# Attention stages: loads issued by GpSimd, and half of each query operand written by ACT and VectorE instead of by transfer

## The chip, the cores and the metric

The kernel runs on one core of one Trainium2 chip. The metric is the device time of one execution in microseconds (us); the time given for a kernel is the median of its runs. A profiled execution is a further one, recorded by the hardware profiler, with its own time.

## The reference, cut to what matters

64 images of 3x128x128 become 64 tokens of width 192 each (4096 tokens), and pass through a first part with a feed-forward layer, attention, and the same feed-forward layer again, then through a second attention with layer norm, and a routed feed-forward layer with three experts. The change touches the two attentions alone. Both compute, for every image by itself, with 12 heads of 16:

```python
qkv = y @ qkv_w + qkv_b                       # q, k, v of 12 heads x 16
scores = einsum('bwqhd,bwkhd->bwhqk', q, k) * dh ** (-0.5)
a = softmax(scores, axis=-1)                  # 64 x 64 per image and head
o = einsum('bwhqk,bwkhd->bwqhd', a, v).reshape(B, N, D)
return o @ proj_w + proj_b                    # and then: x = o + residual
h = _layernorm(h + attention(h))              # the second attention only
```

## The kernel before, in words

`patch_stage`, `ff_stage`, `att_stage` (first attention), `ff_stage`, `att_stage` (second attention), `route_stage` and `moe_stage` run one after the other, with a barrier of all engines between them. Each stage writes out a program for each engine by hand; the engines meet at semaphores. Numbers of 32 bits are split into a high and a low image, and products are taken as high x high, high x low and low x high.

`att_stage` goes over `NT` = 8 tiles of 512 tokens (8 images). A tile has four slots `j` of 128 tokens (a pair of images), counted through as `n = 4 t + j`. A slot takes scores, softmax, products with values and, in the second attention, the output product, residual and layer norm of a pair of images, in a software pipeline over several slots.

What every engine does in a slot, in its program order:

- **TensorE** (`slot` under `@block.tensor`): in the second attention the image means; `scores` (L1146 to L1148, 9 products); the transpose of the normalised output `at_o` of an earlier pair (L1178, L1179); `project` of a later tile (L74 to L78; groups `j` = 1 and 2 of tile t+1 in slots 0 and 1, group 0 of tile t+2 in slot 3); `values` (L85 to L89) of tile t+1 in slot 2; the transposes of the softmax weights of the slot before (L1192); the subtraction of the row maxima (L1155); `values` of tile t in slot 0; the products of weights and values (L1212); the output product `at_pp`, to which the residual `at_res` is added as a product with an identity (L85 and following, L1236 to L1238 in the second attention).
- **ACT**: the high image of the transposed output (L965, L966), the high image of the projection (`project`, L924), the exponential (L972), its high part (L975), a copy of the transposed weights (L979), the value images (L933, L937, L941) and half of the value placement (L750).
- **VectorE**: in the second attention the residual sum, statistics and variance (L1038 to L1046); the row maxima (L1050); the low image of the transposed output (L1055, L1058); the normalised rows (L1074) or the low image of the output (L1067); the low image of the projection (L1019); a copy of the transposed weights (L1081); a value image (L1029); the reciprocal of the sums (L1089) and the normalised output `at_o` (L1094).
- **GpSimd** (`slot` under `@block.gpsimd`): the low part of the weights `at_el` (L875), the power -0.5 of the variance (L878), a value image (`second_rest`, L852), the other half of the value placement (`place_own`, L856, both images in slots 0 and 2), and the stores of results (L889, L894).
- **SP**: transfers alone.

The projection has three groups of 128 rows: group 0 holds keys of 8 heads, group 1 queries of 8 heads, group 2 keys and queries of the last 4 heads. ACT and VectorE write its two images to `ks`. From there SP places it in block form by transfers from one place of on-chip memory to another: keys to `kb` by `place_k` (8 transfers of 32 KB per call), queries to `q` by `place_q` (two of 128 KB per call, one for each image `i` of a pair). `q` has, for the 64 rows of each image, only the columns of that image filled, the others stay zero. In its half of the calls source and target lie on the same partitions.

For tile t, SP's `body` issues: the keys of group 0 of tile t+1 (`place_first`, 16 transfers), the load of `x` for tile t+2, the queries of group 1 (4 transfers), the keys and queries of group 2 (8 and 2 transfers; `place_rest`), then the residual of tile t (`load_res`). A wait in this queue holds up all that stands behind it. The scores of a tile's slot 0 wait for all its placements (`s_pl`). In the first tile GpSimd places group 2.

## Time and profile before

| | |
|---|---|
| median of 3 runs | 1143.62 us (1142.86 to 1149.32) |
| profiled execution | 1144.89 us, of which the span of instructions 1143.3 us |
| TensorE, busy in the span | 915.0 us (80%) |
| VectorE, ACT, GpSimd | 681.5 us (60%), 548.0 us (48%), 379.0 us (33%) |
| mean granted clock of TensorE | 0.905 of full speed |
| bytes moved by transfers | 172.86 MB |

The profile comes from one execution. PE is TensorE's products, PEld its weight loads, DVE is VectorE, POOL is GpSimd; SPq is the queue of SP. Busy time counts instructions that compute; an engine that waits is idle. The first attention lies from about 264 to 507 us of the span, the second from about 667 to 929.

### The profile page before, as it was taken

What the parts mean: (1) busy time and instruction counts of PE and PEld (TensorE: products, weight loads), DVE (VectorE), ACT (ScalarE), POOL (GpSimd) and SP (SyncE); (2) the same over time, 40 slices, a digit from 0 to 9 for tenths busy, and PEclk for the clock granted to TensorE, in tenths of its full rate; (3) what the DMA queues carried; (4) which work ended last, traced back from release to release, by engine and by line L of the source; (5) the groups of instructions that cost most, each with busy time, mean ns of one, the idle gap of its engine ahead of it and who ended that gap; (6) DMA issues with size and microseconds to landing.
All of it is one profiled execution on the core that took longest, in us unless ns stands there. A gap on an engine that the chain in (4) does not pass through costs nothing. (4 is left out here: it accounts for less than half of the span.)

```text
span 1143.3 us, 22352 instructions
## 1 busy us (share of the span) xinstructions
PE 915.0 (80%) x7162; PEld 789.6 (69%) x7162; DVE 681.5 (60%) x1587; ACT 548.0 (48%) x910; POOL 379.0 (33%) x398
## 2 busy tenths in 40 slices
PE   4894799964698999837999836899998844899991
PEld 4884588853587888726888625888888833788890
DVE  3996455531366676624666413676777742688883
ACT  3341333323477887813443225575776503655540
POOL 1342000013244555610212133465666610033333
PEclk9997799996899999977999967898999965999995
DMA  6342576425445556315557353454554004656641
GB/s 257 146 185 110 189 258 235 156 83 148 112 119 142 143 155 176 99 56 153 208 208 252 117 167 84 119 126 122 138 141 129 16 20 162 252 197 225 245 172 30
DMA packets 113611, 172.86 MB, mean 151 GB/s; under 512 B 61952, under 2 KB 71744, under 8 KB 108544
## 3 DMA queue, kind: packets, MB, share of 16 engines
q1 hardware_dynamic: 101888, 138.62, 39.3%
q0 software_dynamic: 11328, 33.11, 8.2%
q8 instruction: 39, 0.64, 0.2%
q14 instruction: 36, 0.29, 0.1%
q10 hardware_dynamic: 320, 0.20, 0.1%
HBM read 94.21 MB, written 40.85 MB: 118 GB/s over the span
## 5 line engine op out<-in xcount | busy, mean ns | idle before, releaser
L875 POOL TENSOR_TENSOR at_el<-at_ee,at_eh 128x768 f16<-128x768 f32 x64 | 105.5, 1649 | 166.8 <-ACT at_vt L941 123.0
L519 ACT ACTIVATE ff_g<-ff_hid,ff_bias 128x512 f32<-128x512 f32 x96 | 65.6, 689 | 146.9 <-PE ff_hid L78 146.9
L557 DVE CAST ff_gh<-ff_g 128x512 fp32r<-128x512 f32 x96 | 52.8, 550 | 95.9 <-ACT ff_g L519 95.4
L1050 DVE TENSOR_REDUCE at_mx<-at_sc 128x12 fp32r<-128x768 f32 x64 | 61.3, 957 | 47.1 <-PE at_sc L1148 45.8
L1146 PE MATMUL at_sc<-kb,q 128*128 128x256 f32 x192 | 62.2, 324 | 30.0 <-DMA q<-at_ks 23.6
L1212 PE MATMUL at_po<-vb,at_et 128*128 128x68 bf16 x1920 | 71.8, 195 | 11.1 <-DVE at_ot L1058 9.1
L1212 PEld LDWEIGHTS at_po<-vb,at_et 128*128 128x128 f16 x1920 | 64.7, 98 | 21.2 <-issue 18.3
L584 PE MATMUL ff_acc<-ff_gh,ff_wh 128*128 128x512 f32 x192 | 76.5, 398 | 0.2 <-DVE ff_gl L559 0.2
L586 PE MATMUL ff_acc<-ff_gl,ff_wh 128*128 128x512 f32 x192 | 76.1, 396 | 0.0
L585 PE MATMUL ff_acc<-ff_gh,ff_wl 128*128 128x512 f32 x192 | 75.6, 394 | 0.0
L856 POOL TENSOR_TENSOR vb<-at_vt,at_one 64x576 bf16<-64x576 bf16 x64 | 73.1, 1141 | 4.9 <-ACT at_vt L941 2.5
L972 ACT ACTIVATE at_ee<-at_sc 128x768 f32<-128x768 f32 x64 | 51.8, 810 | 44.4 <-PE at_sc L1155 44.2
L323 PE MATMUL pe_emb<-pe_wh,pe_xh 128*128 128x192 f32 x192 | 55.9, 291 | 21.4 <-DVE pe_wl L301 14.4
L1621 PE MATMUL mo_acc<-mo_w,mo_gh 128*128 128x384 f32 x240 | 69.5, 362 | 0.2 <-DVE mo_ya L1559 0.2
L559 DVE TENSOR_TENSOR ff_gl<-ff_g,ff_gh 128x512 fp32r<-128x512 f32 x96 | 66.5, 692 | 3.3
L1522 ACT ACTIVATE mo_g<-mo_hid,mo_w 128x512 f32<-128x512 f32 x60 | 41.1, 685 | 55.2 <-PE mo_hid L78 36.6
L74 PE MATMUL ff_hid<-ff_x,ff_wh 128*128 128x512 f32 x96 | 39.4, 411 | 30.8 <-DMA ff_x<-x 30.8
L1146 PEld LDWEIGHTS at_sc<-kb,q 128*128 128x128 f32 x192 | 38.9, 203 | 34.2 <-issue 25.3
L1433 POOL DMA_DIRECT2D out<-mo_out x76 | 40.6, 534 | 59.3 <-issue 47.7
L1622 PE MATMUL mo_acc<-mo_w,mo_gl 128*128 128x192 f32 x240 | 60.2, 251 | 0.0
L965 ACT ACTIVATE at_ot<-at_po,at_cols 128x128 fp32r<-128x128 f32 x64 | 23.5, 367 | 71.0 <-PE at_po L1179 70.6
L1148 PE MATMUL at_sc<-kb,q 128*128 128x256 f32 x192 | 57.1, 297 | 0.0
(271 smaller groups left out, 2917.9 us busy)
## 6 DMA issues: line engine op xcount, KB each, us to landing
mo_w<-expert_first SPq DMA_DIRECT2D x10, 1539.0 KB, 6.2
mo_w<-expert_second SPq DMA_DIRECT2D x10, 1248.0 KB, 8.4
pe_raw<-patches SPq DMA_DIRECT2D x8, 1536.0 KB, 6.6
ff_x<-x SPq DMA_DIRECT2D x16, 768.0 KB, 6.2
at_res<-x SPq DMA_DIRECT2D x16, 768.0 KB, 5.4
kb<-at_ks SPq DMA_DIRECT2D x368, 32.0 KB, 2.0
q<-at_ks SPq DMA_DIRECT2D x92, 128.0 KB, 5.1
x<-pe_out POOLq DMA_DIRECT2D x8, 768.0 KB, 3.9
```

Of the source, the lines that this page charges most:

```text
L519: nc.scalar.activation(g[:, n % HB], hid[n % HB][:], ACT.Gelu_apprx_tanh, bias=bias[:, f:f + 1]).then_inc(s_g, 1)
L559: nc.vector.tensor_tensor(gl[:, n % RING], g[:, n % HB], gh[:, n % RING].bitcast(F32), ALU.subtract).then_inc(s_gl, 1)
L584: nc.tensor.matmul(o, w2(wh, f, k), h, start=f == 0, stop=False)
L585: nc.tensor.matmul(o, w2(wl, f, k), h, start=False, stop=False)
L586: last = nc.tensor.matmul(o, w2(wh, f, k), l, start=False, stop=end)
L856: return lambda dst, src: nc.gpsimd.tensor_tensor(dst, src, ones, ALU.mult)
L875: nc.gpsimd.tensor_tensor(el[:, j % 2], ee[:, j % 2], eh[:, j % 2], ALU.subtract).then_inc(s_el, 1)
L1050: nc.vector.tensor_reduce(mx[:], s3, AX.X, ALU.max).then_inc(s_mx, 1)
L1146: nc.tensor.matmul(o_, qh, kh, start=g != 1, stop=False, skip_group_check=True)
L1212: last = nc.tensor.matmul(o_, et[:, j % 2, e, P * hp:P * hp + P], vb[:, uu, :, 3 * jj + v, hp], start=k == 0, stop=k == len(terms) - 1)
L1621: nc.tensor.matmul(o, h, both, start=f == 0, stop=False, skip_group_check=True)
L1622: last = nc.tensor.matmul(o[:, 0], l, both[:, 0], start=False, stop=f == NC - 1, skip_group_check=True)
```

## The change

The transfers of `x` for tiles 2 and on are issued by GpSimd in slot 0 of the tile that has just finished with that buffer, those of the residual for tiles 2 and on by GpSimd in slot 1 of their own tile; SP issues the residuals of tiles 0 and 1 behind the placements of tile 0. GpSimd places one image of the values in each slot, instead of two in slots 0 and 2. Of the two images of each query group, the one whose rows already lie on the right partitions is written by ACT (high) and VectorE (low) from the projection straight into `q`, ahead of the image in `ks`, from which the other is still placed by transfer: `place_q` issues one transfer instead of two. Per tile these are three more instructions of 64x256 on each of the two engines, two in slot 0 (group 1) and one in slot 1 (group 2).

```diff
-    PLACED = [16 * 16, 16 * 4, 16 * 10]
+    PLACED = [16 * 16, 16 * 2, 16 * 9]
...
         def place_q(eng, u, b, g, r, sem):
-            for i in range(2):
-                to = q[TOK * i:TOK * i + TOK, u, g].rearrange(...)[:, :, TOK * i:TOK * i + TOK]
-                src = ks[r:r + TOK, b, i].rearrange("p k (s n) -> p (k s) n", n=TOK)
-                eng.dma_start(to.bitcast(F32), src.bitcast(F32)).then_inc(sem, 16)
+            i = 1 - r // TOK
+            to = q[TOK * i:TOK * i + TOK, u, g].rearrange(...)[:, :, TOK * i:TOK * i + TOK]
+            src = ks[r:r + TOK, b, i].rearrange("p k (s n) -> p (k s) n", n=TOK)
+            eng.dma_start(to.bitcast(F32), src.bitcast(F32)).then_inc(sem, 16)
+
+        def queries_kept(t, u, j):
+            for i, g in ((), ((0, 0), (1, 1)), ((1, 2),))[j]:
+                r = slice(TOK * i, TOK * i + TOK)
+                src = projected(t, j)[r].rearrange("p (i s n) -> p i s n", i=2, n=TOK)[:, i]
+                yield r, src, *(q[r, u, g, k].rearrange("p (s n) -> p s n", n=P)[:, :, TOK * i:TOK * i + TOK] for k in range(2))
...
                 def body(t, u):
-                    if not (isinstance(t, int) and t >= NT - 1):
-                        place_first(t + 1, 1 - u)
-                    if not (isinstance(t, int) and t >= NT - 2):
-                        load_x(t + 2, u)
-                    if not (isinstance(t, int) and t >= NT - 1):
-                        place_rest(t + 1, 1 - u)
-                    load_res(t, u)
+                    place_first(t + 1, 1 - u)
+                    place_rest(t + 1, 1 - u)

                 place_first(0, 0)
                 place_rest(0, 0)
+                for k in range(2):
+                    sp.dma_start(res[:, k].bitcast(F32), state_res[:, :, k * TILE:k * TILE + TILE]).then_inc(s_res0[k], 16)
                 body(0, 0)
...
# GpSimd, slot(t, u, j)
+                    loads_x = j == 0 and not (isinstance(t, int) and t >= NT - 2)
+                    loads_res = j == 1 and not (isinstance(t, int) and not 2 <= t < NT)
                     if not (isinstance(t, int) and t >= NT):
                         pool.wait_ge(s_eh, n + 1)
                         need(pool, s_t, n - 1)
+                        if loads_x:
+                            pool.wait_ge(s_v, 2 * (t + 1))
+                        if loads_res:
+                            pool.wait_ge(s_pj, (t - 1) * (4 if normed else 2))
                         nc.gpsimd.tensor_tensor(el[:, j % 2], ee[:, j % 2], eh[:, j % 2], ALU.subtract).then_inc(s_el, 1)
...
+                    if value_kept(t, j):
+                        if j % 2 and normed and not (isinstance(n, int) and n < 4):
+                            pool.wait_ge(s_rt, n - 2)
+                        place_own(n, t, u, j // 2, j % 2)
+                    if loads_x:
+                        pool.dma_start(x[:, u].bitcast(F32), state_in[:, :, bass.ds((t + 2) * TILE, TILE)]).then_inc(s_xp[u], 16)
+                    if loads_res:
+                        pool.dma_start(res[:, u].bitcast(F32), state_res[:, :, bass.ds(t * TILE, TILE)]).then_inc(s_res[u], 16)
                     if value_of(t, j):
                         second_rest(*value_of(t, j))
-                    if value_before(t, j):
-                        tv, v = value_before(t, j)
-                        for i in range(2):
-                            if i == 1 and normed and not (isinstance(n, int) and n < 4):
-                                pool.wait_ge(s_rt, n - 2)
-                            place_own(n, tv, u, v, i)
...
# ACT, project(t, u, j)
+                    for r, src, hi, lo in queries_kept(t, u, j):
+                        nc.scalar.activation(hi, src, ACT.Identity, bias=cols[r, j:j + 1]).then_inc(s_qd, 1)
                     nc.scalar.activation(ks[:, j, :, 0], projected(t, j)[:]...).then_inc(s_qkh, 1)
...
# VectorE, project(t, u, j), behind the wait for s_qkh
+                    for r, src, hi, lo in queries_kept(t, u, j):
+                        nc.vector.scalar_tensor_tensor(out=lo, in0=src, scalar=cols[r, j:j + 1], in1=hi.bitcast(F32), op0=ALU.add,
+                                                       op1=ALU.subtract).then_inc(s_qd, 1)
                     nc.vector.scalar_tensor_tensor(out=ks[:, j, :, 1], ...).then_inc(s_qkl, 1)
...
# TensorE, scores of slot 0
+                        pe.wait_ge(s_qkl, 3 * t + 3)
```

`value_kept(t, j)` is true in tiles 1 to 7. TensorE waits for the first two loads of each kind at the semaphores of SP's issues, and for the others at those of GpSimd's.

## Rows read from the trace of the kernel before

**Rows 1.** Windows over the steady part of each attention, all engines: length, busy (instructions).

```profile
core 0: us, PE busy (x) PEld busy (x) DVE busy (x) ACT busy (x) POOL busy (x), PEclk, DMA share, GB/s
284.00:464.00 180.00, 160.50 (x1769) 138.02 (x1770) 109.77 (x227) 133.49 (x230) 88.96 (x71) 0.95 0.52 137
...
686.00:886.00 200.00, 176.84 (x1986) 161.18 (x1986) 135.74 (x361) 128.41 (x220) 112.77 (x114) 0.93 0.49 123
```

**Rows 2.** Waits of PE over the span: us in total, times, longest.

```profile
PE at_pp L85 <- DMA at_res<-x: 16.4, 7, 7.8
```

**Rows 3.** Timeline of PE: start, duration, instruction, idle before it and its releaser.

```profile
311.90 0.55 PE L1146 MATMUL at_sc<-kb,q 128*128 128x256 f32 x1 [5.20 <-DMA q<-at_ks]
...
365.45 0.43 PE L1146 MATMUL at_sc<-kb,q 128*128 128x256 f32 x1 [1.89 <-DMA q<-at_ks]
...
718.74 0.50 PE L85 MATMUL at_pp<-at_wh,at_ot 128*128 128x192 f32 x1 [7.84 <-DMA at_res<-x]
...
747.31 0.33 PE L85 MATMUL at_pp<-at_wh,at_ot 128*128 128x192 f32 x1 [1.28 <-DMA at_res<-x]
...
775.40 0.53 PE L85 MATMUL at_pp<-at_wh,at_ot 128*128 128x192 f32 x1 [2.79 <-DMA at_res<-x]
```

**Rows 4.** Windows around and behind those waits, columns as in rows 1.

```profile
312.00:318.00 6.00, 6.00 (x29) 5.15 (x30) 2.17 (x4) 1.30 (x3) 0.00 (x0) 0.51 0.53 173
365.00:370.00 5.00, 4.55 (x24) 3.96 (x25) 2.20 (x4) 0.78 (x3) 0.00 (x0) 0.66 0.67 203
718.00:724.00 6.00, 5.26 (x22) 5.06 (x23) 2.19 (x7) 0.61 (x2) 1.46 (x2) 0.50 0.22 54
746.00:754.00 8.00, 6.72 (x73) 6.28 (x73) 5.92 (x16) 4.37 (x8) 4.45 (x6) 1.00 0.33 93
776.00:782.00 6.00, 6.00 (x26) 5.65 (x26) 2.65 (x8) 0.61 (x2) 1.98 (x3) 0.50 0.25 65
884.00:892.00 8.00, 7.80 (x45) 7.61 (x46) 3.55 (x10) 1.37 (x3) 3.13 (x4) 0.57 0.18 66
```

**Rows 5.** Timeline of SP's queue, placements of tile 1, first attention.

```profile
300.52 7.79 SPq L758 DMA_DIRECT2D kb<-at_ks  x8
308.35 1.33 SPq L765 DMA_DIRECT2D q<-at_ks  x2
```

**Rows 6.** Instruction groups by line, whole span: busy us, mean ns of one, idle before.

```profile
L856 POOL TENSOR_TENSOR vb<-at_vt,at_one 64x576 bf16<-64x576 bf16 x64 | 73.1, 1141 | 4.9 <-ACT at_vt L941 2.5
...
L1019 DVE SCALAR_TENSOR_TENSOR at_ks<-at_pq,at_cols,at_ks 128x512 fp32r<-128x512 f32 x46 | 34.4, 748 | 25.0 <-ACT at_ks L924 24.6
...
L924 ACT ACTIVATE at_ks<-at_pq,at_cols 128x512 fp32r<-128x512 f32 x46 | 31.4, 683 | 27.4 <-PE at_pq L78 27.2
...
L965 ACT ACTIVATE at_ot<-at_po,at_cols 128x128 fp32r<-128x128 f32 x64 | 23.5, 367 | 71.0 <-PE at_po L1179 70.6
...
L1055 DVE SCALAR_TENSOR_TENSOR at_ot<-at_po,at_cols,at_ot 128x128 fp32r<-128x128 f32 x64 | 22.3, 349 | 26.5 <-ACT at_ot L966 25.2
```

**Rows 7.** Timeline of DVE, image of tile 1's first keys, first attention.

```profile
286.08 0.75 DVE L1019 SCALAR_TENSOR_TENSOR at_ks<-at_pq,at_cols,at_ks 128x512 fp32r<-128x512 f32 x1 [4.29 <-ACT at_ks L924]
```

**Rows 8.** GpSimd's stores at one line: ns min/median/max of an issue, then landing.

```profile
L894 POOL DMA_DIRECT2D x<-at_out x8: 718/720/749, 350.5 to 507.3; - x8
...
DMA to landing us min/median/max: 3.9/5.6/8.4
```

**Rows 9.** Timelines of ACT, DVE and PE, tile 5 of the first attention.

```profile
418.84 0.69 ACT L924 ACTIVATE at_ks<-at_pq,at_cols 128x512 fp32r<-128x512 f32 x1 [0.62 <-PE at_pq L78]
...
421.87 0.23 DVE L1089 RECIPROCAL at_rs<-at_po 128x12 f32<-128x12 f32 x1 [0.73 <-PE at_po L1212]
...
422.94 0.33 PE L1178 MATMUL at_po<-at_idf,at_o 128*128 128x128 f32 x1
...
428.54 0.33 PE L1178 MATMUL at_po<-at_idf,at_o 128*128 128x128 f32 x1 [0.30 <-DVE at_o L1094]
```

**Rows 10.** Timelines of POOL and PE, tile 4 of the second attention.

```profile
820.71 0.56 POOL L878 TENSOR_TENSOR at_rstd<-at_ve,at_half 128x1 f32<-128x1 f32 x1
...
822.66 1.11 PE L1212 MATMUL at_po<-vb,at_et 128*128 128x68 bf16 x30
```

More of the change, by code:

```diff
@@ L653, in att_stage @@
         s_w = m.sems("w_loaded", 4)
-        s_x, s_res = m.sems("x_loaded", 2), m.sems("res_loaded", 2)
+        s_x, s_res0 = m.sems("x_loaded", 2), m.sems("first_res_loaded", 2)
+        s_xp, s_res = m.sems("x_loaded_by_pool", 2), m.sems("res_loaded_by_pool", 2)
         s_one, s_pl, s_pre = m.sem("one"), m.sems("kq_placed", 3), m.sem("preloaded")
-        s_qk, s_qkh, s_qkl = m.sem("qk"), m.sem("qk_hi"), m.sem("qk_lo")
+        s_qk, s_qkh, s_qkl, s_qd = m.sem("qk"), m.sem("qk_hi"), m.sem("qk_lo"), m.sem("queries_kept")
         s_v, s_va, s_vr, s_vb2, s_vr2, s_vc, s_vpa, s_vpp = (m.sem(n) for n in
@@ L716, in value_of, with value_kept @@
             return None
+        def value_kept(t, j):
+            return not (isinstance(t, int) and not 1 <= t < NT)
         def value_before(t, j):
@@ L761, in place_q @@
         def place_q(eng, u, b, g, r, sem):
-            for i in range(2):
-                to = q[TOK * i:TOK * i + TOK, u, g].rearrange("p k (s n) -> p (k s) n", n=P)[:, :, TOK * i:TOK * i + TOK]
-                src = ks[r:r + TOK, b, i].rearrange("p k (s n) -> p (k s) n", n=TOK)
-                eng.dma_start(to.bitcast(F32), src.bitcast(F32)).then_inc(sem, 16)
+            i = 1 - r // TOK
+            to = q[TOK * i:TOK * i + TOK, u, g].rearrange("p k (s n) -> p (k s) n", n=P)[:, :, TOK * i:TOK * i + TOK]
+            src = ks[r:r + TOK, b, i].rearrange("p k (s n) -> p (k s) n", n=TOK)
[5 more added lines that the diff above has]
+                yield r, src, *(q[r, u, g, k].rearrange("p (s n) -> p s n", n=P)[:, :, TOK * i:TOK * i + TOK] for k in range(2))
         with nc.Block() as block:
@@ L805, in place_rest @@
                         place_q(sp, u, 2, 2, TOK, s_pl[2])
-                def load_x(t, u):
-                    sp.wait_ge(s_v, 2 * (t - 1))
-                    sp.dma_start(x[:, u].bitcast(F32), state_in[:, :, bass.ds(t * TILE, TILE)]).then_inc(s_x[u], 16)
-                def load_res(t, u):
-                    need(sp, s_pj, (t - 1) * (4 if normed else 2))
-                    sp.dma_start(res[:, u].bitcast(F32), state_res[:, :, bass.ds(t * TILE, TILE)]).then_inc(s_res[u], 16)
-                def body(t, u):
-                    if not (isinstance(t, int) and t >= NT - 1):
-                        place_first(t + 1, 1 - u)
-                    if not (isinstance(t, int) and t >= NT - 2):
-                        load_x(t + 2, u)
-                    if not (isinstance(t, int) and t >= NT - 1):
-                        place_rest(t + 1, 1 - u)
-                    load_res(t, u)
+                def body(t, u):
+                    place_first(t + 1, 1 - u)
+                    place_rest(t + 1, 1 - u)
                 place_first(0, 0)
                 place_rest(0, 0)
+                for k in range(2):
+                    sp.dma_start(res[:, k].bitcast(F32), state_res[:, :, k * TILE:k * TILE + TILE]).then_inc(s_res0[k], 16)
                 body(0, 0)
@@ L833, in _ @@
                 body(6, 0)
-                body(7, 1)
                 if preload:
@@ L1117, in project @@
                     xs = (x[:, u, 0], x[:, u, 1], x[:, u, 2])
-                    if j == 0:
-                        need(pe, s_x[u], 8 * (t - u) + 16)
+                    if j == 0 and isinstance(t, int) and t < 2:
+                        pe.wait_ge(s_x[u], 16)
+                    elif j == 0:
+                        pe.wait_ge(s_xp[u], 8 * (t - u))
                     first = isinstance(t, int) and t == 0
@@ L1124, in project, with residual_loaded @@
                     product_fm(nc, to, WK, slice(P * j, P * j + P), tuple(by_image(k) for k in xs)).then_inc(s_qk, 1)
+                def residual_loaded(t, u):
+                    if isinstance(t, int) and t < 2:
+                        pe.wait_ge(s_res0[u], 16)
+                    else:
+                        pe.wait_ge(s_res[u], 8 * (t - u))
                 def values(t, u, v):
@@ L1219, in slot @@
                         if a == 0:
-                            need(pe, s_res[uu], 8 * (t - 1 - uu) + 16)
+                            residual_loaded(t - 1, uu)
                         product_fm(nc, pp[:], WO, slice(P * a, P * a + P), (ot[:, uu, 0], ot[:, uu, 1], ot[:, uu, 2]), last=False)
@@ L1233, in slot @@
                             if j == 3:
-                                need(pe, s_res[uu], 8 * (t - uu) + 16)
+                                residual_loaded(t, uu)
                             product_tm(nc, pp[:, 0:D], tuple(ot[:, uu, k, at] for k in range(3)), WO, slice(0, D), last=False)
```

## Prediction

> **What bounds the kernel now.** I first read the busy shares over the attention stages, the only code that changes. In the steady part of the first stage TensorE is busy 160.5 of 180 us, in the second 176.8 of 200 [rows 1]. ACT and VectorE follow with 61 to 74% of the time. So TensorE's own order of work sets the pace, and time can come only from where it stands still, or from where its clock is low. The waits of TensorE's instructions name one repeated wait: the second stage's output product waits seven times for the residual, 16.4 us in all [rows 2]. The timeline gives each wait its place [rows 3]: in the first stage the first scores of tile 1 wait 5.20 us for the queries, those of tile 3 1.89 us; in the second stage the residual of tile 0 is 7.84 us late, that of tile 1 1.28, of tile 2 2.79, and the other four, of 0.69 to 1.84 (tile 6), make up the sum. The windows then show what follows a wait [rows 4]: after those of 5.20, 1.89, 7.84, 2.79 and 1.84 us the granted clock is about half (1.2 instead of 2.4 GHz) for some 3 to 6 us; after the one of 1.28 us it stays at 1.00. The queue of SP says why the data come late [rows 5]: 8 issues of keys take 7.79 us there, two of queries 1.33, and only behind them the residual is issued. By the code SP issues 30 placements and two loads for a tile, some 21 us of issuing in a tile of 25 to 30 us.
>
> **What is removed.** Per tile SP loses three of six query transfers and both loads. At 0.66 us an issue (1.33 us for two) that is 5 x 0.66 = 3.3 us.
>
> First stage, start of tile 1. Three things change. (1) The startup chain gets longer: queries of tile 0 and 1 are now written by ACT and VectorE ahead of the plain images. Costs of such a 64x256 write come from the slopes [rows 6]: ACT 367 ns at 128 columns and 683 at 512, hence 367 + 128 x 0.823 = 472 ns; VectorE 349 and 748, hence 482 ns. GpSimd starts its first transfers behind them, saves one query issue, and reaches its first value step about 0.65 us later; by that the image of tile 1's first keys, on VectorE at 286.08 [rows 7], which releases SP, is 0.65 us later too. Then the query writes of slots 0 and 1 push the first two exponentials, together about 1.7 us (two ACT and two VectorE writes, partly beside TensorE). TensorE so reaches the scores of tile 1, without their wait, at 311.90 - 5.20 + 1.7 = 308.4. (2) SP starts 0.65 us late and loses one load (0.66) and three query issues (2.0) ahead of them, so the last query lands at 311.90 + 0.65 - 2.66 = 309.9, and up to 2 us earlier if the 8 key issues, 0.97 us each while the load is on the same queue, fall back to 0.66. I take 308.9: 3.0 us saved. (3) The wait that is left is short, so the low clock of 312 to 318 goes: 6 x (1 - 0.51) = 2.9. Together 5.9. The two early residual loads that SP issues here lie in its idle time before 286.
>
> First stage, tile 3. 3.3 us less of SP's work, against a wait of 1.89: it goes, and with it the low clock, 5 x (1 - 0.66) = 1.7. Together 3.6.
>
> Second stage, tile 0 to 1. The residual is on chip from the start. TensorE would reach the product at 718.74 - 7.84 + 1.7 = 712.6, needs 1.1 us for it at full clock (2.0 as it was), and starts the scores at 713.8 instead of 720.5; by the sum above the queries are there at 711 to 713. 6.7 us, plus 3.5 us at half clock behind it, 1.7: 8.4.
>
> Second stage, the other six waits. GpSimd issues the residual in slot 1 of its own tile, two slots (some 12 us) ahead of its use. GpSimd's stores of the same size land 3.9 to 8.4 us after their issue, 5.6 in the median [rows 8]. 16.4 - 7.84 = 8.6 us go, and the two falls of the clock, 6 x 0.50 + 8 x 0.43 = 6.4.
>
> Sum of the gains: 5.9 + 3.6 + 8.4 + 8.6 + 6.4 = 32.9 us.
>
> **What is added on ACT and VectorE.** For tiles 1 to 6 of each stage (tile 7 makes no queries for a next one, tile 0 is counted): two writes in slot 0, one in slot 1, on both engines. I walk through tile 5 of the first stage [rows 9]. In slot 0 the ACT image, which starts at 418.84 now, comes 0.75 us later (back-to-back ACT instructions overlap by 0.1) and ends at 420.28; exp starts 0.4 later. VectorE waits for that signal, writes 2 x 0.5 us, and its own image begins at 421.37 instead of 419.93. Queued behind it on VectorE are the copy of the transposed weights, the reciprocal and the normalised output, of which the reciprocal starts at 421.87 now. VectorE had 0.73 us of idle there, so the output ends at 423.75 instead of 422.88. TensorE's transpose of it stands at 422.94 and has no slack: it waits 0.87 us. In slot 1 the same repeats: one ACT write behind a product that is itself 0.9 late, ACT image done at 426.56, VectorE's at 427.87, output at 430.1 instead of 428.49, and the transpose that stands at 428.54, already waiting 0.30, moves to 430.15. So 1.6 us per tile, nothing of which is won back in slots 2 and 3, where TensorE is dense: 6 x 1.6 = 9.6 us. The bounds of this term are 0 (if the engines have more room than this tile shows; not below, since what the writes save is among the gains) and 2.6 a tile (all six writes one behind the other: 3 x 0.38 + 3 x 0.5). I take the walk, since its rows are those of the place itself.
>
> Second stage, tile 4. In slot 0 the output product and the image means stand between the products with values and the scores, some 1.4 us, so the normalised output, 0.87 us later, is still in time. In slot 1 it ends at 820.75 instead of 819.38, and behind it on VectorE stand the residual sum, the statistics and the row maxima of slot 2. The variance is 1.4 us later; GpSimd waits for it at 820.71 [rows 10], then at 822.0, and since the change moves the second half of the value placement (1.14 us [rows 6]) behind this wait, the placement ends at 823.75. The product that stands at 822.66 needs it, and VectorE's last write too, which comes at about the same time: 1.15 us per tile, 6.9 in all, bounds 0 and 2.6 again.
>
> **What is moved to GpSimd.** The nearest rows for an issue are its eight stores of the same 768 KB, 720 ns each [rows 8]; there are 12 loads per stage. In slot 0 the freed second placement (1.14 us) pays for them; in slot 1 placement and load come ahead of the value step, which ACT needs a slot later. An earlier low part of the weights would be a gain, but TensorE hardly waits for it in tiles 1 to 6, so I count none. The new waits ahead of the low part of the weights cost nothing: values of slot 0 are finished before the ACT step that GpSimd already awaits there, and the product counted for the residual lies a tile back. In the second stage the stores of rows now go behind a load in the same queue; two slots later VectorE waits for such a store already by up to 0.5 us. Between 0 and 0.8 us on 12 slots, with slack on VectorE behind it: I take 0.
>
> The Trainium skill speaks against this part: "DMA: Bandwidth & Descriptors", section "SWDGE vs HWDGE vs iDMA", has plain transfers on SP or ACT, since GpSimd writes descriptors to on-chip memory, where VectorE can lock it out; "SBUF — State Buffer", section "A bandwidth-pool intuition that's wrong", gives 3100 ns for such a transfer beside a VectorE copy, against 620 alone. An estimate from that page would be 24 x 2.5 = 60 us of GpSimd time. The eight stores ran beside VectorE's work at 718 to 749 ns each [rows 8], so the trace does not bear it out.
>
> **The sum.** 32.9 - 9.6 - 6.9 = 16.4 us gained. The profiled execution took 1144.9 us, 1.6 more than its span and 1.3 (0.1%) more than the median of the runs. 1144.9 - 16.4 = 1128.5.
>
> **The rivals.** *The engines have room.* If VectorE's and ACT's writes fall into their idle time, only the gains are left: 1144.9 - 32.9 = 1112. For it: both engines idle a third of the stages. Against: the walk finds no slack at the two transposes, in every tile of the first stage. *The loads do not come earlier in effect.* If the residual still ends last in the second stage (a GpSimd held up in slot 1, or the transfer slow among the placements), the 8.6 and 6.4 stay lost: 1144.9 - 17.9 + 16.5 = 1143.5, no change. The same time results if the added writes cost twice the walk, near their bounds of 2.6. For it: GpSimd's slot 1 in the second stage now holds some 5.5 us of about 6.3. Against: the two slots of lead, and the landing of 8.4 us at most. The Trainium skill's rule on GpSimd's transfers ("DMA: Bandwidth & Descriptors", "SWDGE vs HWDGE vs iDMA") would lead here too. *The new waits cost the clock, and the kernel gets slower.* Place: the two transposes per tile of the first stage and the product with values in slot 2 of the second. Price: a fall costs about 2.9 us, 12 tiles make 35: 1163. It decides where the new waits get as long as that of 1.89 us [rows 3], after which the clock fell; after 1.28 us it held [rows 4], and mine are 0.9 to 1.2 long, but two in one tile.
>
> **How the numbers follow.** Forecast 0.55, its own range 1121 to 1136; room 0.15; no gain from the loads or double cost 0.22; clock 0.08. The range of 8 in 10 goes from 1110, just below the first rival, to 1146, just above the second, and leaves out the third and the far tails of the others. A measurement of this kernel tells about 1% from no change, here 11.4 us, so faster means below 1132.2: four fifths of the forecast's share and the first rival, 0.59. Slower means above 1155: 0.08. The rest, 0.33, is within 1%.
>
> **What would show it.** No wait of the output product for the residual; no wait of tile 3's scores for queries; new waits of the transposes for the normalised output of 0.9 and about 1 us in slots 1 and 2 of the first stage; second-stage waits of the value product for the placement; granted clock 1.00 from tile 1 to 6 in both stages; POOL issues of loads near 0.72 us. I am wrong if the loads land after their use, if the transposes do not wait, or if the clock falls in each tile.

## Result, and the profile after

| | before | after |
|---|---|---|
| median of 4 runs each, us | 1145.05 | 1132.30 |
| lowest and highest, us | 1142.86, 1149.32 | 1130.09, 1134.65 |
| profiled execution: time, span, us | 1144.9, 1143.3 | 1134.04, 1132.5 |
| first attention, us | 241.15 | 242.58 |
| second attention, us | 261.59 | 247.05 |

The ratio is 0.9884, with an interval of 0.9845 to 0.9924: some 13 us faster by the medians and 10.8 by the spans, where 16.4 were forecast. The two lower lines run from the first projection's first product to the last output product (first attention) or the last image means (second), read from the timeline of TensorE. The whole gain lies in the second attention. The first is 1.4 us longer; the forecast for it was close to no change (9.5 us won, 9.6 lost).

The steady windows of the kernel after, with the columns of [rows 1]:

```profile
284.00:464.00 180.00, 156.19 (x1762) 135.02 (x1762) 118.98 (x247) 143.51 (x251) 96.56 (x82) 0.96 0.44 122
686.00:886.00 200.00, 185.37 (x2143) 168.19 (x2144) 154.40 (x415) 149.51 (x261) 132.19 (x136) 0.95 0.39 107
```

In the second attention TensorE is busy 185 of 200 us instead of 177, with 8% more of its instructions in the same stretch, and all the other engines do more too. In the first it is less busy than before, 156 of 180: time moved from waits for SP's transfers to waits for VectorE. TensorE's waits by releaser say so (us in all, times, longest):

```profile
PE at_po L1198 <- DVE at_o L1105: 15.0, 15, 1.2
PE at_sc L1166 <- issue: 11.1, 2, 5.7
...
PE at_po L1232 <- DVE at_ot L1069: 7.9, 11, 1.6
...
PE at_po L1232 <- POOL vb L854: 6.1, 9, 2.1
```

The residual's row of [rows 2], 16.4 us, is gone, and no scores of tiles 1 to 7 wait for queries. The first row is the transposes that wait for the normalised output (before: 8 times, 4.0 us in all), the second the first scores of tile 0 in each attention, which stand in the startups (before: 8.66 and 7.90 us, put down to queries), and the last one the products that wait for the split placement; that row is new. The timeline of TensorE, with the scores of tile 1 in each attention and the two transposes of one tile in the first:

```profile
310.43 0.36 PE L1166 MATMUL at_sc<-kb,q 128*128 128x256 f32 x1
...
395.58 0.33 PE L1198 MATMUL at_po<-at_idf,at_o 128*128 128x128 f32 x1 [0.89 <-DVE at_o L1105]
...
401.91 0.33 PE L1198 MATMUL at_po<-at_idf,at_o 128*128 128x128 f32 x1 [1.21 <-DVE at_o L1105]
...
717.24 0.31 PE L1166 MATMUL at_sc<-kb,q 128*128 128x256 f32 x1
```

The row of 310.43 answers to that of 311.90 in [rows 3]: no wait, and yet only 1.5 us earlier. The pair of 0.89 and 1.21 us comes back in tiles 2 to 5 of the first attention (0.71 and 1.12 in tiles 1 and 6). Windows at the places of [rows 4], one over the end of the second attention, and two long ones, from the first row maxima of tile 1 to those of tile 7 in the first attention and on to 886 in the second:

```profile
310.00:316.00 6.00, 5.95 (x74) 5.21 (x71) 4.16 (x10) 5.35 (x11) 2.54 (x2) 1.00 0.19 46
...
718.00:724.00 6.00, 6.00 (x76) 5.56 (x74) 5.01 (x14) 4.95 (x10) 2.43 (x3) 1.00 0.22 54
...
776.00:782.00 6.00, 6.00 (x75) 5.43 (x73) 5.46 (x15) 5.56 (x11) 4.96 (x6) 1.00 0.32 75
884.00:892.00 8.00, 7.39 (x86) 6.61 (x85) 6.42 (x21) 5.84 (x11) 7.03 (x7) 1.00 0.29 89
900.00:908.00 8.00, 6.44 (x80) 6.17 (x80) 4.26 (x15) 0.62 (x2) 1.67 (x3) 0.72 0.08 27
...
311.78:466.00 154.22, 137.55 (x1604) 119.86 (x1605) 107.26 (x226) 127.96 (x229) 89.80 (x76) 1.00 0.44 123
718.90:886.00 167.10, 162.10 (x1957) 148.28 (x1956) 140.22 (x387) 129.75 (x230) 119.36 (x127) 1.00 0.37 105
```

The granted clock, 0.50 to 0.57 there before, is 1.00 after: with the long waits the falls to the lower of its two levels (1.2 instead of 2.4 GHz) are gone too. The 0.96 and 0.95 of the first two windows of this section come from the startups, within which both windows begin. Of the rows here only that at 900, near the end of the stage, shows a fall. Ahead of it stands a wait that was not foreseen; its chain, from the timelines of GpSimd, VectorE and TensorE in the last tile:

```profile
887.99 0.82 POOL L890 DMA_DIRECT2D at_res<-x  x1 [0.30 <-POOL vb L854]
...
889.75 0.58 POOL L895 DMA_DIRECT2D h<-at_out  x1
...
894.84 0.38 DVE L1085 TENSOR_SCALAR at_out<-at_y,at_mv,at_rstd 128x192 f32<-128x192 f32 x1 [1.53 <-DMA h<-at_out]
...
897.88 0.57 POOL L882 TENSOR_TENSOR at_rstd<-at_ve,at_half 128x1 f32<-128x1 f32 x1 [0.93 <-DVE at_ve L1057]
...
899.92 1.76 PE L1232 MATMUL at_po<-vb,at_et 128*128 128x68 bf16 x30 [2.07 <-POOL vb L854]
```

A store of rows, 96 KB, is issued 1.8 us behind a residual load of 768 KB in GpSimd's queue. VectorE waits for it 1.53 us, 5.1 us after its issue; the statistics, the variance, the placement behind it and the product follow one another. It is the longest of six such waits, 4.8 us in all.

Two places outside the tiles also grew. The first rows below are the kernel before (startup scores of slots 1 and 2 of the first attention on TensorE; GpSimd's first instruction of the stage behind it):

```profile
292.29 0.39 PE L1146 MATMUL at_sc<-kb,q 128*128 128x256 f32 x1 [2.26 <-ACT at_ee L972]
...
297.07 0.39 PE L1146 MATMUL at_sc<-kb,q 128*128 128x256 f32 x1 [0.90 <-ACT at_ee L972]
...
514.12 0.09 POOL L476 MEMSET ff_el<- 1x1 f32 x1 [6.12 <-POOLq L102]
```

The same after:

```profile
294.00 0.58 PE L1166 MATMUL at_sc<-kb,q 128*128 128x256 f32 x1 [3.25 <-ACT at_ee L980]
...
300.88 0.39 PE L1166 MATMUL at_sc<-kb,q 128*128 128x256 f32 x1 [0.90 <-ACT at_ee L980]
...
516.41 0.09 POOL L476 MEMSET ff_el<- 1x1 f32 x1 [7.07 <-POOLq L102]
```

The scores of slot 1 are 1.7 us later and those of slot 2, 3.8. And the gap at the end of the attention stage, while its semaphores are cleared, is 7.07 instead of 6.12 us; behind the second attention TensorE's gap grew in the same way, from 6.28 to 7.23.

The loads themselves behave as their neighbours did [rows 8]: 12 residual loads at 0.82 us an issue, landing after 4.8 to 7.7 us (5.6 in the median), two slots ahead of their use.

### The profile page after: what moved, and what is told of

Same layout as the page of the kernel before. It is cut to its first block and busy times, and to the rows that moved or that the text cites. A ratio compares the mean times of both kernels' runs of the same rounds, so it can differ in the third digit from the quotient of the medians.

```text
span 1132.5 us, 22401 instructions
## 1 busy us (share of the span) xinstructions
PE 912.1 (81%) x7162; PEld 785.4 (69%) x7162; DVE 701.5 (62%) x1635; ACT 571.2 (50%) x958; POOL 397.7 (35%) x420
## 5 line engine op out<-in xcount | busy, mean ns | idle before, releaser
L1166 PE MATMUL at_sc<-kb,q 128*128 128x256 f32 x192 | 60.9, 317 | 19.4 <-issue 11.1
L323 PE MATMUL pe_emb<-pe_wh,pe_xh 128*128 128x192 f32 x192 | 56.8, 296 | 20.4 <-DVE pe_wl L301 14.5
L324 PE MATMUL pe_emb<-pe_wl,pe_xh 128*128 128x192 f32 x192 | 55.9, 291 | 0.0
L325 PE MATMUL pe_emb<-pe_wh,pe_xl 128*128 128x192 f32 x192 | 55.8, 291 | 0.0
L1168 PE MATMUL at_sc<-kb,q 128*128 128x256 f32 x192 | 55.7, 290 | 0.0
```

Source lines behind the costliest of these rows:

```text
L1166: nc.tensor.matmul(o_, qh, kh, start=g != 1, stop=False, skip_group_check=True)
```

## Experiments

Ratios are to the kernel before, timed on the same chip. Lengths are those of the two attentions, in us, measured as in the table above, in one profile of each kernel.

| kernel | median, us | ratio [interval] | first | second |
|---|---|---|---|---|
| before | 1145.05 | 1 | 241.15 | 261.59 |
| the change | 1132.30 | 0.9884 [0.9845, 0.9924] | 242.58 | 247.05 |
| loads alone | 1124.21 | 0.9844 [0.9804, 0.9884] | 236.37 | 242.13 |
| queries alone | 1129.40 | 0.9879 [0.9840, 0.9918] | 242.72 | 244.64 |
| loads, placement split | 1125.88 | 0.9840 [0.9782, 0.9898] | 235.09 | 248.23 |
| the change, placement unsplit | 1130.03 | 0.9886 [0.9849, 0.9924] | 242.64 | 243.41 |
| the change, loads behind the store | 1129.27 | 0.9866 [0.9837, 0.9895] | 242.78 | 243.02 |
| the change, low images last | 1134.15 | 0.9916 [0.9886, 0.9945] | 238.26 | 251.52 |
| loads behind the store, split in the first stage alone | 1118.13 | 0.9770 [0.9742, 0.9797] | 234.83 | 240.32 |
| that, and the queries written | 1129.32 | 0.9877 [0.9860, 0.9895] | 241.86 | 244.91 |
| the fastest, one semaphore less | 1119.90 | 0.9788 [0.9767, 0.9808] | 234.56 | 238.75 |
| before, spare semaphores | 1143.74 | 1.0003 [0.9982, 1.0023] | 239.62 | 264.29 |

The last two rows tell how far such lengths differ by themselves, since their work in the attentions is that of another row: 0.3 and 1.6 us against the fastest kernel, 1.5 and 2.7 us against the kernel before. Smaller differences of length are not told apart from none.

**Which half brings the gain.** The change holds two ways of taking issues from SP. *Loads alone*: GpSimd begins the loads, all queries go by transfer, the value placement stays as it was.

```diff
-            for i, g in ((), ((0, 0), (1, 1)), ((1, 2),))[j]:
+            for i, g in ((), (), ())[j]:
...
-                    if value_kept(t, j):
...
+                    if value_before(t, j):
+                        tv, v = value_before(t, j)
+                        for i in range(2):
+                            ...
+                            place_own(n, tv, u, v, i)
```

> Only the loads move to GpSimd; all six query transfers of a tile stay with SP, ACT and VectorE write no queries, GpSimd places both images of the values in slots 0 and 2 as before. Theory (the loads bring the gain, the added writes are pure cost): the residual waits of the second attention and the clock falls behind them go (about 8.5 + 8.5 + 6.5 us), SP gets two issues shorter per tile, which takes most of the query waits of the first attention with it (8 to 9 us); no new waits for the normalised output. 1144 - 30 = about 1114, ratio 0.974. Rival (SP's queue needs the three fewer query transfers): the first attention gains nothing, tile 1 and tile 3 still wait for queries with a clock fall behind, and GpSimd is late in slot 0 with two placements and a load: 1126 to 1130, ratio 0.985 or above.

*Queries alone*: the kernel before, with the queries' writes and the three transfers less.

```diff
-    PLACED = [16 * 16, 16 * 4, 16 * 10]
+    PLACED = [16 * 16, 16 * 2, 16 * 9]
...
+                    for r, src, hi, lo in queries_kept(t, u, j):
+                        nc.scalar.activation(hi, src, ACT.Identity, bias=cols[r, j:j + 1]).then_inc(s_qd, 1)
```

> Only the query writes of ACT and VectorE with three fewer transfers per tile; SP still issues both loads, GpSimd's program is as before. Theory (a shorter SP queue also brings the residual earlier, the writes cost 1.2 to 1.5 us per tile in the first attention and up to 0.6 in the second): the waits for the residual shrink by the 2 us of issuing that now stand no longer ahead of it, to zero in most tiles, but tile 0 of the second attention still waits 4 to 6 us; 1133 to 1140, ratio 0.99 to 0.997. Rival (only moving the loads helps): the residual waits stay as they were, the writes cost 8 to 12 us: 1152 or more, ratio above 1.006.

The loads alone win 18.3 us by the medians of that chip, the queries alone 13.1, about as much as the change. The ratio of the loads alone lies below that of the change, though their intervals meet; both attentions are shorter, by 6.2 and 4.9 us. TensorE's waits of the second kernel:

```profile
PE at_po L1191 <- DVE at_o L1106: 14.2, 14, 1.2
...
PE at_pp L85 <- DMA at_res<-x: 3.2, 3, 1.4
```

With the loads still on SP, three query transfers less a tile cut the residual's 16.4 us to 3.2. So either half alone makes SP's queue nearly short enough, and their gains overlap: together they would be 31 us if they added, and are 13. That issues count, and not bytes, is shown for the loads alone, which move as much as before (172.85 MB); the queries alone also move 6.3 MB less, which is not separated. The loads alone fell some 10 us short of what was expected of them, in part since GpSimd in slot 0 of the first attention now holds two placements and a load:

```profile
PE at_pt L1213 <- POOL at_el L879: 11.2, 18, 1.6
```

The low part of the weights is up to 1.6 us late, 18 times (14 times and 7.3 us before). That is what the split placement is good for: with it the row is 6.2 us and 14 times. But these are 3.9 us more than before, not 10. VectorE also waits 13.6 us in all, 3.2 at most, for stores of rows that stand behind a load in GpSimd's queue; how much of that reaches TensorE is not shown.

**The placement.** *Loads, placement split*: the loads alone, with the changed kernel's split. *The change, placement unsplit*: its opposite.

```diff
 (the change, placement unsplit)
-                    if value_kept(t, j):
-                        ...
-                        place_own(n, t, u, j // 2, j % 2)
+                    if value_before(t, j):
+                        tv, v = value_before(t, j)
+                        for i in range(2):
+                            ...
+                            place_own(n, tv, u, v, i)
```

> As the run with the loads alone, with GpSimd's value placement spread over all four slots as in the change. Theory: the second placement of slot 1 stands behind the wait for the variance, so the products with values of slot 2 in the second attention wait for it. Without VectorE's added writes the variance is not late, so the wait is 0 to 0.3 us per tile instead of 0.58, and the tail of tile 7 keeps its 2 us: 1 to 4 us slower than the loads alone. Rival (spreading frees GpSimd in slot 0 for the loads): 1 to 3 us faster than the loads alone.

> The changed kernel with GpSimd's placement of both images back in slots 0 and 2. Theory: the waits of the products for the placement (0.58 us in each of tiles 1 to 6, 2.07 in the last tile) go: 3 to 6 us faster than the changed kernel, 1127 to 1130, ratio 0.983 to 0.987; the waits for the normalised output in the first attention (0.89 and 1.21 us) stay. Rival (the waits were VectorE's last low image, which comes at the same time): VectorE becomes the releaser, no change against the changed kernel.

In the first attention the split wins 1.3 us over the loads alone, less than two profiles of one kernel differ, and nothing in the change. In the second the stage is 6.1 us longer with it beside the loads, and 3.6 us in the change, where all waits of TensorE for the placement (eight there, 5.9 us) vanish without it. The first of these is not the placement's. The loads with the split:

```profile
PE at_sc L1184 <- DVE at_out L1085: 5.8, 4, 1.9
...
PE at_po L1231 <- POOL vb L854: 1.6, 3, 1.1
```

The placement keeps TensorE waiting for 1.6 us in all; what waits longer are the image means, for VectorE's rows, and VectorE waits for stores (14.2 us in all). Nor do the waits of 0.58 to 0.61 us give back their length in the change: without them tiles 1 to 7 of the second attention take 0.7 us less, and 2.5 of the 3.6 us lie in the last tile, of which more below. The ratios, taken on different chips, do not tell the change with and without the split apart (0.9886 and 0.9884), so the expectation of a faster kernel was missed.

**The end of the second attention.** The loads as the last step of their slot, behind the store of rows.

```diff
                         pool.dma_start(hidden[bass.ds((n - 4) * P, P), :], out[:, j % 2]).then_inc(s_st[j % 2], 16)
+                    if loads_x:
+                        pool.dma_start(x[:, u].bitcast(F32), ...).then_inc(s_xp[u], 16)
+                    if loads_res:
+                        pool.dma_start(res[:, u].bitcast(F32), ...).then_inc(s_res[u], 16)
```

> The changed kernel, with GpSimd's two loads issued as the last step of their slots, behind the store of the rows, instead of ahead of the value step. Theory: the wait of 2.07 us of the product with values in the last tile comes from a store that is queued right behind a load of the residual: VectorE waits 1.53 us for the store's end, and the statistics, the placement and the product follow. Then both waits go, the second stage is 1 to 3 us shorter (244 to 246 instead of 247.05 us), ratio 0.986 to 0.988. Rival: the placement is late there because of the variance alone; then the wait stays at about 2 us and the ratio at 0.988.

TensorE and VectorE at the same place:

```profile
898.25 1.09 PE L1232 MATMUL at_po<-vb,at_et 128*128 128x68 bf16 x30 [1.11 <-POOL vb L854]
```

```profile
892.63 0.65 DVE L1085 TENSOR_SCALAR at_out<-at_y,at_mv,at_rstd 128x192 f32<-128x192 f32 x1
```

VectorE's wait for the store is gone, and so are the other five. No such wait stands in any of the four kernels with the loads behind the store, against 4.8 to 14.2 us in the five with the loads ahead of it. The second attention is 4.0 us shorter, 2.8 of that in its last tile. The product's wait for the placement only halves: 1.11 us are left with no store ahead of them. So the theory explains about half of that wait. What is left is not its rival's, as GpSimd's timeline shows:

```profile
894.60 1.63 POOL L879 TENSOR_TENSOR at_el<-at_ee,at_eh 128x768 f16<-128x768 f32 x1 [0.87 <-ACT at_eh L983]
...
896.20 0.57 POOL L882 TENSOR_TENSOR at_rstd<-at_ve,at_half 128x1 f32<-128x1 f32 x1
```

The power no longer waits for the variance; it stands behind the low part of the weights, which waited for ACT, and the placement follows it. Nor is the length of the last tile a measure of the store alone. The windows from 24 to 28 us behind its first row maxima, in the change, with the loads behind the store, in the fastest kernel with the queries written and in that with one semaphore less:

```profile
898.38:902.38 4.00, 2.46 (x34) 2.49 (x35) 2.43 (x6) 0.31 (x1) 1.81 (x3) 0.71 0.07 25
```

```profile
897.66:901.66 4.00, 2.76 (x44) 2.49 (x44) 2.90 (x10) 0.93 (x3) 0.94 (x2) 1.00 0.07 25
```

```profile
893.52:897.52 4.00, 4.00 (x52) 4.00 (x49) 1.94 (x6) 0.80 (x1) 0.81 (x2) 0.61 0.07 25
```

```profile
887.06:891.06 4.00, 3.22 (x56) 2.92 (x53) 3.01 (x11) 1.42 (x3) 0.92 (x3) 1.00 0.07 25
```

In the last two TensorE's waits of over 0.4 us in the last tile are the same to 0.01 us, and yet it takes 42.29 us in one and 39.42 in the other: the clock fell earlier. So of the 2.8 us the store accounts for the 0.96 of the wait. Most of the rest is that the work from this product to the next transposes took 4.35 instead of 2.75 us, at the lower clock in the change and at full clock without the store's wait; whether the longer wait made the clock fall is not shown.

**The end of both stages.** Twenty semaphores more in each attention of the kernel before, and, in the fastest kernel, one less.

```diff
+        m.sems("spare", 20)
```

> The kernel before with 20 semaphores more in each attention stage, which nothing waits for or adds to. Theory: what grew at the end of both stages (TensorE stands idle 7.23 us ahead of the stage behind, 6.28 before) is the stage's clearing of its semaphores, 0.95 us for 5 more, 0.19 us each. Then 20 make 3.8 us a stage: the idle time is 10.1 us, the kernel 7.6 us longer, ratio 1.0066. Rival: the end of the stage waits for a queue of GpSimd or SP that the change made later; then the idle time stays at 6.3 us and the ratio at 1.000.

```diff
-        s_xp, s_res = m.sems("x_loaded_by_pool", 2), m.sems("res_loaded_by_pool", 2)
+        s_xp, s_res = m.sem("x_loaded_by_pool"), m.sems("res_loaded_by_pool", 2)
```

> The fastest kernel so far, with one semaphore instead of two for the inputs that GpSimd loads. Theory: the longer idle time at the end of both stages (7.1 us instead of 6.25 for GpSimd in the first) grows by each semaphore on which GpSimd's own transfers count, four of them, 0.22 us each; then it is 6.9 us here. Rival: it comes with GpSimd's loads or its longer code, whatever they count on; then it stays at 7.1 us. The time stays within 0.1% of the fastest kernel, ratio 0.976 to 0.978, by either.

GpSimd's row behind the first attention, with the spares and with one less:

```profile
510.60 0.09 POOL L476 MEMSET ff_el<- 1x1 f32 x1 [6.25 <-POOLq L102]
```

```profile
509.01 0.09 POOL L476 MEMSET ff_el<- 1x1 f32 x1 [7.14 <-POOLq L102]
```

Both theories on semaphores fell: 20 more add 0.13 us (ratio 1.0003, 0.9982 to 1.0023), and one less among those that GpSimd's transfers count on takes nothing away (ratio 0.9788, 0.9767 to 0.9808). The gap is 7.07 to 7.34 us in each kernel in which GpSimd begins the loads and 6.12 to 6.34 in each in which SP does, so it comes with them; by what way stays open.

**The transposes of the first attention.** VectorE's low images moved from ahead of the transposed weights' copy to the slot's end.

```diff
-                    if project_of(t, u, j):
-                        project(*project_of(t, u, j))
                     if not (isinstance(n, int) and not 1 <= n < LASTS + 1):
                         dve.wait_ge(s_t, n)
...
+                    if project_of(t, u, j):
+                        project(*project_of(t, u, j))
```

> The changed kernel, with VectorE's writes of the low images (queries and plain image) moved from ahead of the copy of the transposed weights to the end of the slot, behind the normalised output. Theory: in the first stage the transposes wait 0.89 and 1.21 us a tile only because the normalised output is queued on VectorE behind those writes. Then these waits go, the tiles take 24.6 to 25 us instead of 25.7 and the first stage about 236 us instead of 242.6; the keys' transfers leave some 1.5 us later, with slack from tile 2 on; 1125 us, ratio 0.982 to 0.985. Rival: the time of the engines is what counts, not the order: then the row maxima of the next slot, now behind the writes, are late, exponentials and their transposes wait by as much, and the ratio is 0.988 or more.

```profile
PE at_pq L74 <- DVE at_ks L1030: 14.1, 11, 2.5
...
PE at_po L1232 <- POOL vb L854: 5.8, 13, 1.7
...
PE at_po L1198 <- DVE at_o L1103: 2.7, 3, 1.1
```

The order on VectorE was indeed what the transposes waited for: 15.0 us became 2.7. But the next projection now waits for the low image (14.1 us instead of 6.1), 1.37 us in each of tiles 1 to 6 of the first attention. These tiles take 25.0 to 25.7 us instead of 25.6 to 25.8, and with a start and a tail that are 0.4 and 1.2 us shorter the stage wins 4.3 us. The second attention got 4.5 us longer; its products wait eight times for the placement, as in the change, and 4.9 us in all instead of 5.9, and what made it longer stays open. The ratio, 0.9916, is the rival's. The rival was right in kind: the writes' time counts wherever they stand, though what was late is the projection, not the row maxima.

**The writes by themselves.** *Loads behind the store, split in the first stage alone* puts together what had won: the loads by GpSimd, behind the store, the split where it helps, all queries by transfer.

```diff
-                    if value_kept(t, j):
+                    if not normed and value_kept(t, j):
                         ...
                         place_own(n, t, u, j // 2, j % 2)
+                    if normed and value_before(t, j):
+                        ... (both placements, as before)
```

> The loads by GpSimd and the queries by transfer, as in the run of the loads alone; value placement split over two slots in the first stage only, both parts in one slot in the second, the loads behind the store, one semaphore less. Theory: each part keeps what it won alone: 235.1 us for the first stage (the loads with the split placement), 241 to 242 us for the second (the loads with the placement unsplit), so 1121 to 1123 us, ratio 0.980 to 0.983. Rival: with the load behind the store and the value step the residual or the input lands late again, waits of over 1 us come back, and the ratio is 0.985 or more.

*That, and the queries written* is the same kernel with the queries of the change.

```diff
-            for i, g in ((), (), ())[j]:
+            for i, g in ((), ((0, 0), (1, 1)), ((1, 2),))[j]:
```

> The fastest kernel so far (loads by GpSimd behind the store, value placement split in the first stage alone), and in it the queries by ACT and VectorE again instead of by transfer. Theory: once the loads have left SP the query writes win nothing and cost their place in VectorE's order: the transposes wait 0.89 and 1.21 us a tile again, the first stage takes 242 to 243 us instead of 234.8, the second 241 to 243 instead of 240.3; 1128 us, ratio 0.984 to 0.988. Rival: the split placement and the order of loads and store made the fastest kernel fast, and the query writes cost no more than what they save on SP: ratio 0.976 to 0.980.

The first is the fastest kernel of the study, 2.3% under the one before, beyond its expectation. The waits of the first and of the second:

```profile
PE at_sc L1171 <- DMA q<-at_ks: 18.9, 4, 8.4
...
PE at_sc L1171 <- DMA kb<-at_ks: 5.1, 3, 2.5
...
PE at_po L1203 <- DVE at_o L1111: 4.0, 8, 1.1
```

```profile
PE at_po L1204 <- DVE at_o L1111: 14.2, 14, 1.2
```

The waits for queries of the first row are, but for 1.72 and 0.62 us in tiles 3 and 5 of the first attention, those of the two startups, which stood there before the change too. The second row is the scores of tile 1 in each attention (2.48 and 1.64 us) and of tile 6 in the first (0.98), which wait for keys. The writes cost 11.2 us between the two kernels, by medians of two chips, and 9.4 against the kernel with one semaphore less, timed on the same chip: 7.0 in the first attention, where the transposes wait again, and 4.6 in the second: 1.2 in its start, 1.8 in its tiles and 1.6 in its last tile, whose length hangs on the clock, as shown above.

What they cost a tile is read where no transfer is late. The first row maxima of tiles 1 and 2 in the first attention, on VectorE, without and with the writes:

```profile
310.67 0.96 DVE L1067 TENSOR_REDUCE at_mx<-at_sc 128x12 fp32r<-128x768 f32 x1 [2.50 <-PE at_sc L1173]
...
334.77 0.96 DVE L1067 TENSOR_REDUCE at_mx<-at_sc 128x12 fp32r<-128x768 f32 x1 [0.53 <-PE at_sc L1173]
```

```profile
309.89 0.96 DVE L1067 TENSOR_REDUCE at_mx<-at_sc 128x12 fp32r<-128x768 f32 x1
...
335.66 0.96 DVE L1067 TENSOR_REDUCE at_mx<-at_sc 128x12 fp32r<-128x768 f32 x1 [0.53 <-PE at_sc L1174]
```

That is 24.10 and 25.77 us; tiles 3 and 6 give 24.16 and 25.73, 24.08 and 25.54. So the writes cost 1.5 to 1.7 us in such a tile. Tiles 2, 4 and 5 take 25.1 to 26.3 us without the writes, as behind them the scores wait for SP's queries or keys (1.72, 0.62 and 0.98 us), and 25.7 to 25.8 with them.

## Why the prediction held, point by point

**The gains of the second attention.** Right in mechanism and close in size. Its start was to win 8.4 us. Measured by the first row maxima of each tile on VectorE, the startup is 1.1 us longer and tile 0 to 1 takes 25.44 instead of 32.94, so 6.4. Tiles 1 to 7 were to win 8.6 + 6.4 and lose 6.9, 8.1 net; they took 155.5 instead of 166.0 us, 10.6, less 2.4 given back in the tail, so 8.2. That this is so near to 8.1 is luck in part: the placement cost less than was counted, and the tail was not counted. The stage as a whole: 14.5 won where 16.5 were forecast.

**The split placement.** The mechanism was right, the size not: 1.15 us a tile were forecast, and the wait is 0.58 to 0.61 in tiles 1 to 6. Taking the split away gave 3.6 us, not 6.9, and only 0.7 of it in tiles 1 to 7, so without them other waits take most of their place there.

**The writes of the first attention.** Forecast: 0.87 and about 1 us at the two transposes, 1.6 a tile, 9.6 in all. Seen: 0.89 and 1.21 us. Beside the loads with the same placement and no writes the stage is 242.58 - 235.09 = 7.5 us longer, and 7.0 in the pair of kernels at the end. But in the tiles of that pair in which no transfer is late it is 1.5 to 1.7 us a tile. So the walk through one tile found the right two instructions and the right price; the stage differs by less than 9.6 us because without the writes SP is still late ahead of some tiles.

**The start of tile 1, first attention.** Here a term was mis-sized. The wait and the low clock went as forecast, but the query writes push the scores of slots 1 and 2 by 1.7 and 3.8 us, where I took 1.7 for both slots together: both slots hold writes. TensorE is ready at 311.90 - 5.20 + 3.8 = 310.5, and starts at 310.43; the forecast was 308.9. The queries come in time, so it is the writes and no longer SP that set this start. From the first projection to the row maxima of tile 1 the stage won 2.3 us, not 5.9. Tile 3, with the wait of 1.89 us, went from 27.55 to 25.80; with the cost of 1.6 us in it that is 3.4 won, 3.6 forecast. Both waits are those of one profile: with the spare semaphores, in the same work, that of tile 1 is 3.61 us, and the other stands at tile 4 (1.62 us).

**Costs taken as nothing.** The stores of rows behind a load in one queue: I gave them up to 0.8 us an occurrence, took 0 and counted on slack on VectorE. That VectorE waited for such stores by up to 0.5 us in the kernel before was misread; its waits say 1.8:

```profile
DVE at_out L1074 <- DMA h<-at_out: 3.0, 3, 1.8
```

In the steady tiles of the change VectorE waits five times, 0.46 to 0.96 us, and tiles 1 to 7 are 1.2 us longer than without these waits, no more than two profiles of one kernel differ. In the last tile there was no slack: of the 2.07 us on TensorE 0.96 went with VectorE's 1.53. The longer end of both stages, 0.95 us each, is in no step of the prediction.

**The rivals.** The engines have no room: the waits at the transposes are there. The loads came early enough: no residual wait is left. The clock did not fall in each tile: it is 1.00 in the two long windows over tiles 1 to 6 of both attentions, so waits of 0.9 and 1.2 us in one tile did not bring it down, as that of 1.28 us had not [rows 4]. The length of a wait does not decide it by itself, as the rival took it to: in the loads alone the clock was 0.50 some 3 us behind a wait of 1.21 us (image means, tile 2 of the second attention), and in the fastest kernel it stayed 1.00 behind one of 2.48 us (scores of tile 1, first attention). The loads' issue on GpSimd was to be near 0.72 us and was 0.82. The Trainium skill's "SBUF — State Buffer" ("A bandwidth-pool intuition that's wrong") gives 3.1 us for such a transfer beside a VectorE copy; no run here shows that price, with VectorE busy 66 and 77% of the first two windows above.

**The sum.** In the profiled executions: 1.4 us lost in the first attention, 14.5 won in the second, 1.2 lost between the two, 1.3 behind the second (0.95 us each of these at the stages' ends), and 0.1 won ahead of them: 10.8 us of span but for rounding, 16.4 forecast. The large terms were right in kind, and errors of both signs partly offset each other, which is luck: the two starts won 5.6 us less than forecast, and the ends of the stages and the last tile lost some 4.3 that were not counted, while the placement's waits in tiles 1 to 6 made 3.5 us of the 6.9. That either half would have sufficed, and that the written queries cost more than they win once the loads are gone, the prediction did not see: it added what both halves take from SP without asking how much SP needed to lose.

## What to carry to other kernels

When an issuing queue is late by a few us a tile, count how much it has to lose before adding up cures: past that point a second cure brings only its cost, which here was 9 to 11 us of the 25 to be had. Walk the engine that takes over the work through one tile in program order, from the moved instruction to whatever the bounding engine takes from it next; reordering alone moved that wait and did not remove it. Put a large load behind a small store in one queue, not ahead of it, if an engine waits for the store: here that took all of the 4.8 us of such waits. And before reading a difference of stage lengths, compare two kernels that do the same there: here they differed by up to 2.7 us.

## Not expected of the hardware

The gap at the end of a stage grew by about 0.95 us in every kernel in which GpSimd begins the loads; 20 more semaphores to clear left it nearly as it was (6.25 against 6.12 us). SP's own issues became cheaper: eight key transfers took 5.66 us at the place of [rows 5] instead of 7.79, 0.71 us each instead of 0.97. The prediction had thought of the load on the same queue as the reason, and that is not it. In the kernel with the queries alone the load stands there still, and the eight take as little:

```profile
297.99 0.62 SPq L817 DMA_DIRECT2D at_x<-y  x1
...
301.28 5.45 SPq L758 DMA_DIRECT2D kb<-at_ks  x8
```

Taking either the loads or half of the queries from the queue was enough (5.77 us with the loads alone); by what way stays open.
